# Zero products as fillers at the start, another order of loads and small products, another order at the end

## The chip, the cores and the metric

The kernel runs on one core of a Trainium2 chip. The metric is the device time of one execution in microseconds (us). TensorE (PE) multiplies matrices into PSUM, VectorE (DVE), ScalarE (ACT) and GpSimd (POOL) work on elements, SyncE (SP) issues DMAs; ACT can issue DMAs too. Each engine runs its own list of instructions in order, and semaphores tie the lists together.

## The reference

For 32 samples of 256 rows and 256 features, `x` passes through two residual steps (B = 32, S = D = 256, `cond` is one row of 256 per sample):

```
u  = gelu(cond @ W_proj + b_proj)
x1 = x + (u @ W_u)[:, None, :] + x @ W_e
Q1, K1 = rows of cond (equal for all positions), Q2 = x1 @ Wq2 + bq2, K2 = x1 @ Wk2 + bk2
V  = concat(cond, x1) @ Wv + bv
A  = softmax(Q2 K2^T / 16) - alpha * softmax(Q1 K1^T / 16)
out = x1 + A @ V
```

The softmax of the `cond` part is uniform, so it comes down to one number per sample; the `cond` part of V and `u @ W_u` are one column per sample.

## The kernel before, in words

All samples are held transposed, features on the 128 partitions. Products with float32 accuracy are made from operands split in a high and a low part (`_h`, `_l`, type fp32r): high x high, high x low and low x high, 12 matmuls of 256 columns for one 256x256x256 product. The inner functions of the TensorE block make one product each for sample i: `rows_of_x1(i)` (x1, into `o_ps`, from `x_h`/`x_l` and `w_h`/`w_l`, the weight W_e + 1), `queries(i)` (x1 times H = Wq2 Wk2^T, into `t_ps`), `values(i)` (into `v_ps`), `scores(i)` (into `s_ps`) and `mix(i)` (A v, added onto x1 in `o_ps`). Buffer numbers and digits are left out in the profile's names: `x_h` stands for `x_h` and `x1_h`, `a_exp` for `a1_exp`, `wv_in` for `wv1_in` and `wv2_in`.

The other engines follow each product: ACT writes the high part (`x1_high`, `t_high`, `v_high`, `a_high`) and DVE the low part (`x1_low`, `t_low`, `v_low`); POOL splits `x` itself and makes `a_low`. After the scores DVE takes the row maximum (`maximum`, `exponent_bias`), ACT the exponentials (`exponent`), DVE the reciprocal of the sums (`denominator`), ACT the normalised A (`normalise`); A is transposed on DVE in 32x32 blocks (`blocks`) and by a round trip through DRAM. For the last two samples TensorE transposes it instead (`transposes`, `last_transposes`). DVE adds `rowT` and writes the output tile (`output`), SP stores it.

The order of every engine is written out by hand. A step i of the main loop on TensorE is scores(i), mix(i-2), queries(i+1), values(i+1), rows_of_x1(i+2). Ahead of the loop stand the loads in SP's list, the small products with `cond` (`vector_product`: u, r, q1, k1, c, each 4 float32 matmuls of 32 columns, which the profile counts as 8; h0 with 1 column), the product H (float32, line 389), rows_of_x1(0) and (1), queries(0), values(0) and `sums`. `keep_warm` puts 128-column transposes of the identity into `v_ps` between them. On DVE `heads_of_cond`, `uniform_softmax` and `p1_columns` work on the small products' results.

Of the kernel before, what the change touches and what calls it, by code (L numbers as in the profile page):

```python
# [10 lines left out]
P = 128  # L11


def build(nc, x_columns, we_rows, wu_rows, wp_rows, wq1_rows, wk1_rows, wq2_columns, wk2_columns, wv1_rows, wv2_rows,
# [12 lines left out]
    NX, NO, NP, NV = 4, 3, 4, 3  # L27
# [3 lines left out]
    with ExitStack() as ctx:  # L31
# [22 lines left out]
        ident = sb("ident", [P, P])  # L54
        ones = sb("ones", [P, P])
# [65 lines left out]
        prep_pe = {n: sem("pe_" + n) for n in ("u", "r", "h", "h0", "heads", "sums")}  # L121
# [15 lines left out]
        av_done, o_done = sem("av_done"), sem("o_done")  # L137

# [10 lines left out]
        last_ps = (s_ps[:, 0, :], t_ps[:, 0, :])  # L149
# [10 lines left out]
        WARM_UP = 7  # L160

        @block.sync
        def _(sp):
            def load(j):

                if j >= NX:
                    sp.wait_ge(xs_done, j - NX + 1)
                sp.dma_start(x_col[:, j % NX], x_columns[j]).then_inc(x_loaded[j % NX], 16)

            sp.dma_start(wp_in[:], wp_rows).then_inc(ld["wp"], 16)  # L170
            sp.dma_start(wu_in[:], wu_rows).then_inc(ld["wu"], 16)
# [44 lines left out]
            for i in range(B - 4, B - 1):  # L216
# [40 lines left out]
        def _(pe):  # L257
# [29 lines left out]
            def queries(i):  # L287

                n = i % 2
                for e in range(DT):  # L290
                    c0 = slice(e * P, (e + 1) * P)
                    split_product(t_ps[:, e, :],
                                  [(h_h[:, c, c0], x1_h[:, n, c, :]) for c in range(DT)]
                                  + [(h_h[:, c, c0], x1_l[:, n, c, :]) for c in range(DT)], start=(e == 0))
                if i == 0:
                    pe.wait_ge(prep_sb["hl"], DT)
                for e in range(DT):
                    c0 = slice(e * P, (e + 1) * P)
                    last = split_product(t_ps[:, e, :], [(h_l[:, c, c0], x1_h[:, n, c, :]) for c in range(DT)], start=False)
                last.then_inc(t_done, 1)  # L300
# [76 lines left out]
            keep_warm(3)  # L377
# [3 lines left out]
            keep_warm(5)  # L381
# [9 lines left out]
            pe.wait_ge(ld["bias"], 16)  # L391
            vector_product(h0_ps, wk2T_in, biasT[:, :, BROW["bq2"]:BROW["bq2"] + 1]).then_inc(prep_pe["h0"], 1)

            pe.wait_ge(prep_sb["hh"], DT)
            pe.wait_ge(x1l_done, 1)
            queries(0)
            pe.wait_ge(xs_done, 2)
            rows_of_x1(1)
# [13 lines left out]
            pe.wait_ge(prep_sb["c"], 1)  # L412
# [3 lines left out]
            for i in range(B - 2):  # L416
                scores(i)
                if i >= 2:
                    mix(i - 2)
                pe.wait_ge(x1l_done, i + 2)  # L420
# [5 lines left out]
                if i == 1:  # L426
                    pe.wait_ge(prep_sb["sums"], 1)
# [19 lines left out]
        def _(act):  # L447
# [87 lines left out]
            last.then_inc(a_done, 1)  # L535
            a_high(B - 3)
            v_high(B - 1)
            act.wait_ge(at_done, 1)
            copy(a_h[:, (B - 2) % 2], t_ps[:]).then_inc(ah_done, 1)
# [3 lines left out]
                       scale=r_den[:, 0:1]).then_inc(a_done, 1)  # L543
            act.wait_ge(at_done, 2)
            copy(a_h[:, (B - 1) % 2, 0, :], last_ps[0]).then_inc(ah_done, 1)

        @block.vector
        def _(dve):
# [50 lines left out]

            dve.wait_ge(ident_made, 1)  # L600
# [107 lines left out]
            output(B - 3)  # L708
            output(B - 2)
# [60 lines left out]
```

## Time and profile before

| | |
|---|---|
| time, median of 3 runs (lowest to highest) | 254.09 us (253.60 to 254.83) |
| the profiled execution: time, span | 253.47 us, 251.7 us |
| busy share of the span: PE, DVE, ACT, POOL | 97%, 65%, 61%, 49% |
| the chain that ended last, by engine | PE 92%, DVE 4%, ACT 1%, DMA 1% |

The span runs from the first to the last instruction that the profile shows; the profiled execution's time is 1.77 us longer. The chain is followed back from the last instruction, at each step to what released it. In a timeline a row gives the start, the duration of the group, the engine, the line, what is written from what, the count, and in brackets the idle time of the engine before it and what ended it. Matmuls overlap, so the pace of TensorE is read from start to start of two rows, not from durations.

### The profile page before, as it was taken

How to read it: one execution, taken by the hardware profiler on the slowest of the kernel's cores; microseconds unless marked ns; L12 is line 12 of the kernel's file. 1: busy time of each engine (PE TensorE's matmuls, PEld its weight loads, DVE VectorE, ACT ScalarE, POOL GpSimd, SP SyncE). 2: the span in 40 equal slices, each digit the busy share in tenths (PEclk: the TensorE clock that was granted, in tenths of full speed). 3: DMA queues.
4: the chain of work that ended last, by engine and by line, in shares of the span. 5: the costliest groups of instructions: out<-in, count | busy, mean ns of one | idle time of the engine just before them, and what ended most of it. 6: DMA issues, size and time to landing. Idle time of an engine off the chain costs nothing.

```text
span 251.7 us, 5492 instructions
## 1 busy us (share of the span) xinstructions
PE 244.7 (97%) x2003; PEld 242.4 (96%) x2003; DVE 164.8 (65%) x383; ACT 154.3 (61%) x395; POOL 122.4 (49%) x104
## 2 busy tenths in 40 slices
PE   6999999999999999999999999999999999999993
PEld 5999899999999999999999999999999999999993
DVE  0566766666667766676677766666677666766674
ACT  3442567776666667766666677766666677666660
POOL 2951445554666544445666444456665444452220
PEclk9999999999999999999999999999999999999999
DMA  6900135555354544554453544545434444433213
GB/s 209 378 6 0 62 113 163 168 164 136 87 168 162 160 145 156 168 159 137 128 172 113 163 149 159 167 126 169 132 123 159 151 152 169 147 103 129 83 44 125
DMA packets 32714, 35.26 MB, mean 140 GB/s; under 512 B 4016, under 2 KB 19632, under 8 KB 32688
## 3 DMA queue, kind: packets, MB, share of 16 engines
q1 hardware_dynamic: 32400, 34.88, 43.2%
q8 instruction: 16, 0.26, 0.4%
q14 instruction: 10, 0.08, 0.1%
q10 hardware_dynamic: 288, 0.04, 0.1%
HBM read 18.65 MB, written 16.25 MB: 139 GB/s over the span
## 4 chain that ended last, share of the span: by engine, by line
PE 92%; DVE 4%; ACT 1%; DMA 1%; issue 0%; DVEq 0%; ACTq 0%
PE o_ps L269 35%; PE v_ps L269 18%; PE t_ps L269 18%; PE s_ps L269 17%; PE o_ps L263 2%; DMA condT<-in_cond_columns 1%; PE s_ps L263 1%; PE v_ps L348 1%; PE v_ps L389 1%; DVE x_l L554 1%; DVE neg_max L579 1%; DVE o_sb L598 1%; ACT a_cut L496 0%; ACT e_nat L486 0%; DVE t_l L561 0%
## 5 line engine op out<-in xcount | busy, mean ns | idle before, releaser
L237 POOL TENSOR_TENSOR a_l<-a_keys,a_h 128x512 fp32r<-128x512 f32 x30 | 39.0, 1299 | 101.6 <-ACT a_h L481 101.6
L486 ACT ACTIVATE e_nat<-s_ps,exp_bias 128x256 f32<-128x256 f32 x64 | 29.8, 471 | 65.9 <-DVE exp_bias L588 65.9
L245 POOL TENSOR_TENSOR x_h<-x_col,zeros 128x512 fp32r<-128x512 f32 x32 | 41.8, 1306 | 14.6 <-PE o_ps L269 10.4
L574 DVE STREAM_TRANSPOSE a_blocks<-a_cut 128x512 f32<-128x512 f32 x30 | 21.3, 712 | 34.9 <-ACT a_cut L496 34.9
L247 POOL TENSOR_TENSOR x_l<-x_col,x_h 128x512 fp32r<-128x512 f32 x32 | 41.5, 1296 | 2.5
L554 DVE SCALAR_TENSOR_TENSOR x_l<-o_ps,rT,x_h 128x256 fp32r<-128x256 f32 x64 | 28.0, 479 | 15.5 <-ACT x_h L466 15.5
L496 ACT ACTIVATE a_cut<-e_nat,neg_alpha_p,r_den 128x256 f32<-128x256 f32 x60 | 32.8, 594 | 7.1 <-DVE r_den L592 7.1
L466 ACT ACTIVATE x_h<-o_ps,rT 128x256 fp32r<-128x256 f32 x64 | 26.9, 473 | 6.8 <-PE o_ps L269 3.7
L561 DVE SCALAR_TENSOR_TENSOR t_l<-t_ps,h0T,t_h 128x256 fp32r<-128x256 f32 x64 | 28.0, 479 | 2.1 <-ACT t_h L472 1.8
L472 ACT ACTIVATE t_h<-t_ps,h0T 128x256 fp32r<-128x256 f32 x64 | 26.2, 458 | 1.4 <-PE t_ps L269 1.4
L269 PE MATMUL t_ps<-x_h,h_h 128*128 128x256 f32 x128 | 25.8, 283 | 1.0 <-DVE x_l L554 1.0
L269 PE MATMUL o_ps<-a_h,v_h 128*128 128x256 f32 x128 | 25.7, 282 | 0.7 <-DVE a_h L711 0.7
L269 PE MATMUL o_ps<-x_l,w_h 128*128 128x256 f32 x128 | 26.1, 286 | 0.0
L269 PE MATMUL v_ps<-wv_l,x_h 128*128 128x258 f32 x128 | 26.1, 286 | 0.0
L269 PE MATMUL o_ps<-x_h,w_h 128*128 128x256 f32 x128 | 26.0, 285 | 0.0
L269 PE MATMUL v_ps<-wv_h,x_h 128*128 128x258 f32 x128 | 26.0, 284 | 0.0
L269 PE MATMUL s_ps<-x_h,t_h 128*128 128x256 f32 x128 | 25.8, 283 | 0.0
L269 PE MATMUL v_ps<-wv_h,x_l 128*128 128x258 f32 x128 | 25.8, 282 | 0.0
L269 PE MATMUL s_ps<-x_l,t_h 128*128 128x256 f32 x128 | 25.7, 282 | 0.0
L269 PE MATMUL t_ps<-x_l,h_h 128*128 128x256 f32 x128 | 25.5, 280 | 0.0
L269 PE MATMUL o_ps<-a_h,v_l 128*128 128x256 f32 x128 | 25.3, 279 | 0.0
L567 DVE TENSOR_TENSOR v_l<-v_ps,v_h 128x512 fp32r<-128x512 f32 x32 | 21.8, 681 | 0.8 <-ACT v_h L477 0.8
(102 smaller groups left out, 533.5 us busy)
## 6 DMA issues: line engine op xcount, KB each, us to landing
x_col<-in_x_columns SPq DMA_DIRECT2D x32, 256.0 KB, 3.1
out<-o_sb SPq DMA_DIRECT2D x31, 256.0 KB, 3.2
a_dram<-a_blocks SPq DMA_DIRECT2D x30, 256.0 KB, 2.0
a_keys<-a_dram SPq DMA_DIRECT2D x120, 64.0 KB, 2.0
wv_in<-in_wv_rows SPq DMA_DIRECT2D x2, 256.0 KB, 5.4
wk2T_in<-in_wk_columns SPq DMA_DIRECT2D x1, 257.0 KB, 4.6
wp_in<-in_wp_rows SPq DMA_DIRECT2D x1, 256.0 KB, 2.8
wu_in<-in_wu_rows SPq DMA_DIRECT2D x1, 256.0 KB, 3.3
```

What stands on the lines that cost most here:

```text
L237: nc.gpsimd.tensor_tensor(a_l[:, i % 2].rearrange("p k (s b j) -> p (k s) b j", s=ST, b=QB), keys_of(i), a_h[:, i % 2].bitcast(F32).rearra ...
L245: nc.gpsimd.tensor_tensor(x_h[:, j % 2], x_col[:, j % NX], zeros[:], ALU.add).then_inc(xh_done, 1)
L247: nc.gpsimd.tensor_tensor(x_l[:, j % 2], x_col[:, j % NX], x_h[:, j % 2].bitcast(F32), ALU.subtract).then_inc(xs_done, 1)
L269: last = mm(dst, l, r, start=(start and n == 0), stop=(n == len(terms) - 1), skip_group_check=True)
L466: last = activation(x1_h[:, i % 2, t, :], o_ps[:, i % NP, t, :], ACT.Identity, bias=rT[:, t, i:i + 1])
L472: last = activation(t_h[:, i % 2, e, :], t_ps[:, e, :], ACT.Identity, bias=h0T[:, e:e + 1])
L486: last = activation(e_nat[:, s, :], s_ps[:, s, :], ACT.Exp, bias=exp_bias[:, s:s + 1], accum_out=den[:, s:s + 1])
L496: last = activation(a_cut[:, :, :, s, :].rearrange("p q k j -> p k q j"), e_nat[:, s, :].rearrange("p (k q j) -> p k q j", k=DT, q=QB), AC ...
L554: last = stt(out=x1_l[:, i % 2, t, :], in0=o_ps[:, i % NP, t, :], scalar=rT[:, t, i:i + 1], in1=x1_h[:, i % 2, t, :].bitcast(F32), op0=ALU ...
L561: last = stt(out=t_l[:, i % 2, e, :], in0=t_ps[:, e, :], scalar=h0T[:, e:e + 1], in1=t_h[:, i % 2, e, :].bitcast(F32), op0=ALU.add, op1=AL ...
L567: tt(v_l[:, i % NV], v_ps[:, :, 0:D], v_h[:, i % NV].bitcast(F32), ALU.subtract).then_inc(vl_done, 1)
L574: nc.vector.transpose(a_blocks[:, i % 2].rearrange("p q e -> p (q e)"), a_cut[:].rearrange("p q k s j -> p (q k s j)")).then_inc(blocks_do ...
```

## The change

Start: `keep_warm` goes; instead `idle` multiplies a zeroed fp32r tile (256 columns) into `v_ps`, 11 times ahead of u and 5 times between u and r; nothing stands between r and rows_of_x1(0). SP's list loads x(0) second, W_e third and W_u fourth (before: W_u second, x(0) third, W_e fourth), and moves wq1, wk1, wv2 and wv1. q1 goes between H and queries(0), h0 and k1 behind queries(0), c behind scores(0). `queries` makes its four products with the high part first and waits for the low part of x1 only behind them. On DVE x1_low(1) goes behind `heads_of_cond`, and `p1_columns` ahead of the first `maximum`; on ACT the dummy exponential, which loads the table, goes behind the copy of `w_h`.

End: `v_h`/`v_l` have four buffers, not three, so that scores(31) can go ahead of mix(28), (29) and (30), and last_transposes(31) ahead of mix(30); they write into `v_ps`. DVE puts `v_low(31)` and `output(28)` behind `exponent_bias(31)` and ahead of `denominator(31)`. Outputs 29 and 30 are written by ACT, and ACT issues the store of the second half of output 31.

On TensorE, the start of the list before, with the transposes (line 348) between u (`s_ps<-condT,wp_in`), r (`o_ps<-uT,wu_in`) and the first rows of x1:

```order
L348 MATMUL v_ps<-ident 128x128 x7
L263 MATMUL s_ps<-condT,wp_in 128x32 x4
L348 MATMUL v_ps<-ident 128x128 x3
L263 MATMUL o_ps<-uT,wu_in 128x32 x4
L348 MATMUL v_ps<-ident 128x128 x5
L269 MATMUL o_ps<-x_h,w_h 128x256 x2
```

And the same place after the change, where `idle_in` is the tile of zeros:

```order
L355 MATMUL v_ps<-idle_in 128x256 x11
L268 MATMUL s_ps<-condT,wp_in 128x32 x4
L355 MATMUL v_ps<-idle_in 128x256 x5
L268 MATMUL o_ps<-uT,wu_in 128x32 x4
L274 MATMUL o_ps<-x_h,w_h 128x256 x2
```

The last transposes are gone, and the others are products of 256 columns.

On DVE, the list before around the first row maximum (`neg_max`); `c_col` to `a_diff` are `uniform_softmax`, `a_sum` to `a_row_sum` are `p1_columns`:

```order
L644 TENSOR_SCALAR c_col<-o_ps 128x1
L645 TENSOR_SCALAR a_neg<-o_ps 128x32
L647 SCALAR_TENSOR_TENSOR a_diff<-o_ps,a_neg 128x32
L567 TENSOR_TENSOR v_l<-v_ps,v_h 128x512
L579 TENSOR_REDUCE neg_max<-s_ps 128x2
L586 SCALAR_TENSOR_TENSOR neg_top<-neg_max,c_col,v_ps 128x2
L588 SCALAR_TENSOR_TENSOR exp_bias<-neg_top,c_col,v_ps 128x2
L652 TENSOR_SCALAR a_sum<-a_exp 128x32
L654 RECIPROCAL a_rec<-a_sum 128x32
```

After the change the same place reads:

```order
L658 TENSOR_SCALAR c_col<-o_ps 128x1
L659 TENSOR_SCALAR a_neg<-o_ps 128x32
L661 SCALAR_TENSOR_TENSOR a_diff<-o_ps,a_neg 128x32
L578 TENSOR_TENSOR v_l<-v_ps,v_h 128x512
L666 TENSOR_SCALAR a_sum<-a_exp 128x32
L668 RECIPROCAL a_rec<-a_sum 128x32
L671 SCALAR_TENSOR_TENSOR alpha_p<-a_exp,alpha_in,a_rec 128x32
L674 TENSOR_SCALAR neg_alpha_p<-alpha_p 128x32
L675 TENSOR_SCALAR a_row_sum<-alpha_p 128x32
L590 TENSOR_REDUCE neg_max<-s_ps 128x2
```

The five instructions of `p1_columns` now stand between `v_low(0)` and the maximum.

On DVE, the end of the list before, from `maximum(31)` to `a_nat` of sample 31, which the last transposes wait for:

```order
L579 TENSOR_REDUCE neg_max<-s_ps 128x2
L586 SCALAR_TENSOR_TENSOR neg_top<-neg_max,c_col,v_ps 128x2
L588 SCALAR_TENSOR_TENSOR exp_bias<-neg_top,c_col,v_ps 128x2
L704 TENSOR_TENSOR a_l<-t_ps,a_h 128x512
L592 RECIPROCAL r_den<-den 128x2
L707 TENSOR_SCALAR a_nat<-e_nat,r_den,neg_alpha_p 128x256
```

And after the change:

```order
L590 TENSOR_REDUCE neg_max<-s_ps 128x2
L597 SCALAR_TENSOR_TENSOR neg_top<-neg_max,c_col,v_ps 128x2
L599 SCALAR_TENSOR_TENSOR exp_bias<-neg_top,c_col,v_ps 128x2
L578 TENSOR_TENSOR v_l<-v_ps,v_h 128x512
L609 TENSOR_TENSOR o_sb<-o_ps,rowT 128x512
L603 RECIPROCAL r_den<-den 128x2
L719 TENSOR_SCALAR a_nat<-e_nat,r_den,neg_alpha_p 128x256
L721 TENSOR_TENSOR a_l<-t_ps,a_h 128x512
```

`a_l` of sample 30 went behind the reciprocal, and `v_low(31)` and `output(28)` came ahead of it.

The diff, cut to its core:

```diff
-    NX, NO, NP, NV = 4, 3, 4, 3
+    NX, NO, NP, NV = 4, 3, 4, 4
...
+        idle_in = sb("idle_in", [P, S], F32R)
...
-        last_ps = (s_ps[:, 0, :], t_ps[:, 0, :])
+        last_ps = (v_ps[:, 0, 0:S], v_ps[:, 1, 0:S])
...
-        WARM_UP = 7
+        IDLE_FIRST, IDLE_SECOND = 11, 5
...
             sp.dma_start(wp_in[:], wp_rows).then_inc(ld["wp"], 16)
-            sp.dma_start(wu_in[:], wu_rows).then_inc(ld["wu"], 16)
             load(0)
             sp.dma_start(we_in[:], we_rows).then_inc(ld["we"], 16)
+            sp.dma_start(wu_in[:], wu_rows).then_inc(ld["wu"], 16)
...
-            for t in range(DT):
-                sp.wait_ge(o_done, B + t)
-                sp.dma_start(out[B - 1][:, t, :], o_sb[:, (B - 1) % NO, t, :]).then_inc(o_stored[(B - 1) % NO], 16)
+            for i in range(B - 3, B - 1):
+                sp.wait_ge(o_by_act, i - (B - 4))
+                sp.dma_start(out[i], o_sb[:, i % NO]).then_inc(o_stored[i % NO], 16)
+            sp.wait_ge(o_last, 1)
+            sp.dma_start(out[B - 1][:, 0, :], o_sb[:, (B - 1) % NO, 0, :]).then_inc(o_stored[(B - 1) % NO], 16)
...
+                pe.wait_ge(x1h_done, i + 1)
+                for e, c0 in enumerate(halves):
+                    split_product(t_ps[:, e, :], [(h_h[:, c, c0], x1_h[:, n, c, :]) for c in range(DT)], start=(e == 0))
+                pe.wait_ge(x1l_done, i + 1)
+                for e, c0 in enumerate(halves):
+                    split_product(t_ps[:, e, :], [(h_h[:, c, c0], x1_l[:, n, c, :]) for c in range(DT)], start=False)
...
-            def keep_warm(n):
+            def idle(n):
                 for _ in range(n):
-                    nc.tensor.transpose(v_ps[:, 1, 0:P], ident[:], ident[:])
+                    mm(v_ps[:, 1, 0:S], idle_in[:, 0:P], idle_in[:])
...
-            pe.wait_ge(ident_made, 1)
-            keep_warm(WARM_UP)
-
+            pe.wait_ge(idle_made, 1)
+            idle(IDLE_FIRST)
...
-            keep_warm(3)
+            idle(IDLE_SECOND)
             pe.wait_ge(prep_sb["u"], 1)
             pe.wait_ge(ld["wu"], 16)
             vector_product(r_ps, wu_in, uT).then_inc(prep_pe["r"], 1)
-            keep_warm(5)
...
-            vector_product(k1_ps, wk1_in, condT)
-            pe.wait_ge(ld["wv1"], 16)
-            vector_product(c_ps, wv1_in, condT).then_inc(prep_pe["heads"], 1)
+            vector_product(k1_ps, wk1_in, condT).then_inc(prep_pe["heads"], 1)
...
                 scores(i)
+                if i == 0:
+                    pe.wait_ge(prep_sb["sums"], 1)
+                    pe.wait_ge(ld["wv1"], 16)
+                    vector_product(c_ps, wv1_in, condT).then_inc(prep_pe["c"], 1)
                 if i >= 2:
                     mix(i - 2)
-                pe.wait_ge(x1l_done, i + 2)
                 queries(i + 1)
...
             queries(B - 1)
-            mix(B - 4)
...
             scores(B - 1)
+            mix(B - 4)
             transposes(B - 2)
             mix(B - 3)
+            last_transposes(B - 1)
             mix(B - 2)
-            last_transposes(B - 1)
             mix(B - 1)
...
-            activation(warm[:, 1:2], ident[:, 0:1], ACT.Exp)
             act.wait_ge(prep_sb["w"], 1)
             copy(w_h[:], we_in[:]).then_inc(prep_sb["wh"], 1)
+            activation(warm[:, 1:2], ident[:, 0:1], ACT.Exp)
...
+            for i in range(B - 3, B - 1):
+                act.wait_ge(av_done, i + 1)
+                act.wait_ge(o_stored[i % NO], 16 * (i // NO))
+                for t in range(DT):
+                    last = activation(o_sb[:, i % NO, t, :], o_ps[:, i % NP, t, :], ACT.Identity, bias=rowT[:, t, i:i + 1])
+                last.then_inc(o_by_act, 1)
+            act.wait_ge(o_last, DT)
+            act.dma_start(out[B - 1][:, 1, :], o_sb[:, (B - 1) % NO, 1, :]).then_inc(o_stored[(B - 1) % NO], 16)
...
             heads_of_cond()
+            x1_low(1)
             uniform_softmax()
+            v_low(0)
+            p1_columns()
...
-                if i == 0:
-                    p1_columns()
                 if i == 1:
+                    c_of_cond()
                     rows()
...
-            output(B - 4)
-            v_low(B - 1)
             maximum(B - 1)
             exponent_bias(B - 1)
-            dve.wait_ge(ah_done, B - 1)
-            tt(a_l[:, (B - 2) % 2], t_ps[:], a_h[:, (B - 2) % 2].bitcast(F32), ALU.subtract).then_inc(al2_done, 1)
+            v_low(B - 1)
+            output(B - 4)
             denominator(B - 1)
```

## Rows read from the trace of the kernel before

**Rows 1.** Stretches: length, busy time PE, PEld, DVE, ACT, POOL; granted clock, DMA share, GB/s

```profile
8.00:10.00 2.00, 2.00 (x11) 1.92 (x11) 1.66 (x2) 0.31 (x1) 2.00 (x4) 1.00 1.04 395
...
34.20:234.18 199.98, 199.98 (x1683) 199.98 (x1682) 137.26 (x311) 131.30 (x338) 105.24 (x82) 1.00 0.46 146
```

**Rows 2.** Timeline of TensorE at the start

```profile
1.52 1.75 PE L348 MATMUL v_ps<-ident 128*128 128x128 f32 x7 [1.52 <-POOL ident L229]
...
3.72 1.91 PE L263 MATMUL s_ps<-condT,wp_in 128*128 128x32 f32 x8 [0.44 <-DMA condT<-in_cond_columns]
...
6.19 1.92 PE L263 MATMUL o_ps<-uT,wu_in 128*128 128x32 f32 x8
...
8.94 0.77 PE L269 MATMUL o_ps<-x_h,w_h 128*128 128x256 f32 x2
...
10.78 0.65 PE L269 MATMUL o_ps<-x_h,w_l 128*128 128x256 f32 x4
11.27 1.90 PE L389 MATMUL v_ps<-wk2T_in,wq2T_in 128*128 128x257 f32 x8
```

**Rows 3.** Timeline at the start: SP's second load, and who splits x(0) and W_e

```profile
1.17 0.42 SPq L171 DMA_DIRECT2D wu_in<-in_wu_rows  x1
...
6.05 1.26 POOL L245 TENSOR_TENSOR x_h<-x_col,zeros 128x512 fp32r<-128x512 f32 x1 [3.97 <-DMA x_col<-in_x_columns]
...
6.62 1.04 DVE L604 TENSOR_TENSOR we_in<-we_in,ident 128x128 f32<-128x128 f32 x2 [6.62 <-DMA we_in<-in_we_rows]
...
7.39 1.40 POOL L247 TENSOR_TENSOR x_l<-x_col,x_h 128x512 fp32r<-128x512 f32 x1
...
7.70 0.62 ACT L462 CAST w_h<-we_in 128x512 fp32r<-128x512 f32 x1
```

**Rows 4.** DMA issues: executions, KB, median us from issue to landing

```profile
wu_in<-in_wu_rows SPq DMA_DIRECT2D x1, 256.0 KB, 3.3
```

**Rows 5.** Timeline of TensorE: c, values(0), sums, and later scores(2)

```profile
18.46 1.06 PE L263 MATMUL o_ps<-condT,wv_in 128*128 128x32 f32 x8
19.35 0.49 PE L269 MATMUL v_ps<-wv_h,x_h 128*128 128x258 f32 x2
...
20.90 0.58 PE L414 MATMUL o_ps<-heads,ones 128*128 128x33 f32 x4
...
34.20 0.44 PE L269 MATMUL s_ps<-x_h,t_h 128*128 128x256 f32 x2
```

**Rows 6.** Timeline of DVE around the first row maximum

```profile
21.91 0.68 DVE L567 TENSOR_TENSOR v_l<-v_ps,v_h 128x512 fp32r<-128x512 f32 x1
23.02 0.69 DVE L579 TENSOR_REDUCE neg_max<-s_ps 128x2 f32<-128x512 f32 x1 [0.43 <-PE s_ps L269]
...
24.20 0.17 DVE L652 TENSOR_SCALAR a_sum<-a_exp 128x32 f32<-128x32 f32 x1
...
25.18 0.17 DVE L661 TENSOR_SCALAR a_row_sum<-alpha_p 128x32 f32<-128x32 f32 x1
...
32.07 0.17 DVE L592 RECIPROCAL r_den<-den 128x2 f32<-128x2 f32 x1 [0.70 <-ACT e_nat L486]
```

**Rows 7.** Timeline of all engines at the end

```profile
236.18 0.50 PE L269 MATMUL t_ps<-x_h,h_h 128*128 128x256 f32 x2 [0.41 <-DVE x_l L554]
...
238.25 0.84 ACT L472 ACTIVATE t_h<-t_ps,h0T 128x256 fp32r<-128x256 f32 x2
...
240.55 0.40 PE L269 MATMUL s_ps<-x_h,t_h 128*128 128x256 f32 x2
...
242.18 0.69 DVE L579 TENSOR_REDUCE neg_max<-s_ps 128x2 f32<-128x512 f32 x1
...
244.54 0.17 DVE L592 RECIPROCAL r_den<-den 128x2 f32<-128x2 f32 x1 [0.49 <-ACT e_nat L486]
...
245.48 0.30 PE L343 MATMUL s_ps<-ident,a_nat 128*128 128x128 f32 x1
...
246.82 0.48 PE L269 MATMUL o_ps<-a_h,v_h 128*128 128x256 f32 x2 [0.71 <-DVE a_h L711]
```

More of the change, by code:

```diff
@@ L120, in build @@
         pad_made = sem("pad_made")
-        prep_pe = {n: sem("pe_" + n) for n in ("u", "r", "h", "h0", "heads", "sums")}
+        prep_pe = {n: sem("pe_" + n) for n in ("u", "r", "h", "h0", "heads", "sums", "c")}
         prep_sb = {n: sem("sb_" + n) for n in ("w", "wh", "wl", "u", "r", "hh", "hl", "h0", "c0", "vh", "vl", "w2h", "w2l", "q1", "heads",
@@ L137, in build @@
         av_done, o_done = sem("av_done"), sem("o_done")
+        o_by_act, o_last = sem("o_by_act"), sem("o_last")
+        idle_made = sem("idle_made")
         def pieces(bank):
@@ L215, in _ @@
             load_keys(BY_DMA - 1)
-            for i in range(B - 4, B - 1):
+            for i in range(B - 4, B - 3):
                 store_out(i)
-            for t in range(DT):
-                sp.wait_ge(o_done, B + t)
-                sp.dma_start(out[B - 1][:, t, :], o_sb[:, (B - 1) % NO, t, :]).then_inc(o_stored[(B - 1) % NO], 16)
+            for i in range(B - 3, B - 1):
[3 more added lines that the diff above has]
+            sp.dma_start(out[B - 1][:, 0, :], o_sb[:, (B - 1) % NO, 0, :]).then_inc(o_stored[(B - 1) % NO], 16)
             for n in range(NO):
@@ L289, in queries @@
                 n = i % 2
[L290 to L294, printed above, removed]
+                halves = [slice(e * P, (e + 1) * P) for e in range(DT)]
+                pe.wait_ge(x1h_done, i + 1)
[4 more added lines that the diff above has]
+                    split_product(t_ps[:, e, :], [(h_h[:, c, c0], x1_l[:, n, c, :]) for c in range(DT)], start=False)
                 if i == 0:
                     pe.wait_ge(prep_sb["hl"], DT)
-                for e in range(DT):
-                    c0 = slice(e * P, (e + 1) * P)
+                for e, c0 in enumerate(halves):
                     last = split_product(t_ps[:, e, :], [(h_l[:, c, c0], x1_h[:, n, c, :]) for c in range(DT)], start=False)
@@ L337, in last_transposes @@
             def last_transposes(i):
-                pe.wait_ge(al2_done, 1)
+                pe.wait_ge(vl_done, B)
+                pe.wait_ge(bias_done, B)
                 for s in range(ST):
@@ L390, in _ @@
                 last.then_inc(prep_pe["h"], 1)
[L391 to L398, printed above, removed]
             pe.wait_ge(prep_sb["r"], 1)
@@ L401, in _ @@
             vector_product(q1_ps, wq1_in, condT)
+            pe.wait_ge(prep_sb["hh"], DT)
+            queries(0)
+            pe.wait_ge(ld["bias"], 16)
+            vector_product(h0_ps, wk2T_in, biasT[:, :, BROW["bq2"]:BROW["bq2"] + 1]).then_inc(prep_pe["h0"], 1)
             pe.wait_ge(ld["wk1"], 16)
-            vector_product(k1_ps, wk1_in, condT)
-            pe.wait_ge(ld["wv1"], 16)
-            vector_product(c_ps, wv1_in, condT).then_inc(prep_pe["heads"], 1)
+            vector_product(k1_ps, wk1_in, condT).then_inc(prep_pe["heads"], 1)
+            pe.wait_ge(xs_done, 2)
+            rows_of_x1(1)
             pe.wait_ge(pad_made, 1)
@@ L411, in _ @@
             pe.wait_ge(prep_sb["heads"], 1)
-            pe.wait_ge(prep_sb["c"], 1)
             for c in range(DT):
@@ L426, in _ @@
                 if i == 1:
-                    pe.wait_ge(prep_sb["sums"], 1)
+                    pe.wait_ge(prep_sb["c"], 1)
                 if i >= 2:
@@ L432, in _ @@
             scores(B - 2)
-            pe.wait_ge(x1l_done, B)
             queries(B - 1)
-            mix(B - 4)
             pe.wait_ge(vl_done, B - 1)
@@ L535, in _ @@
             last.then_inc(a_done, 1)
+            v_high(B - 1)
             a_high(B - 3)
-            v_high(B - 1)
-            act.wait_ge(at_done, 1)
-            copy(a_h[:, (B - 2) % 2], t_ps[:]).then_inc(ah_done, 1)
             exponent(B - 1)
@@ L543, in _ @@
                        scale=r_den[:, 0:1]).then_inc(a_done, 1)
+            act.wait_ge(at_done, 1)
+            copy(a_h[:, (B - 2) % 2], t_ps[:]).then_inc(ah_done, 1)
             act.wait_ge(at_done, 2)
             copy(a_h[:, (B - 1) % 2, 0, :], last_ps[0]).then_inc(ah_done, 1)
+            for i in range(B - 3, B - 1):
[6 more added lines that the diff above has]
+            act.dma_start(out[B - 1][:, 1, :], o_sb[:, (B - 1) % NO, 1, :]).then_inc(o_stored[(B - 1) % NO], 16)
         @block.vector
@@ L598, in output @@
                 tt(o_sb[:, i % NO], o_ps[:, i % NP], rowT[:, :, i:i + 1].to_broadcast([P, DT, S]), ALU.add).then_inc(o_done, 1)
+            nc.vector.memset(idle_in[:].bitcast(F32), 0.0).then_inc(idle_made, 1)
             dve.wait_ge(ident_made, 1)
@@ L624, in _ @@
             t_low(0)
-            x1_low(1)
             def heads_of_cond():
@@ L636, in heads_of_cond, with c_of_cond @@
                 last.then_inc(prep_sb["heads"], 1)
+            def c_of_cond():
+                dve.wait_ge(prep_pe["c"], 1)
                 for t in range(DT):
@@ L678, in _ @@
                     x1_low(i + 1)
-                else:
-                    v_low(0)
                 maximum(i)
                 exponent_bias(i)
-                if i == 0:
-                    p1_columns()
                 if i == 1:
+                    c_of_cond()
                     rows()
@@ L707, in _ @@
             ts(a_nat[:, 1, 1, :], e_nat[:, 1, :], r_den[:, 1:2], neg_alpha_p1[:, B - 1:B], ALU.mult, ALU.add).then_inc(a2_done, 1)
-            output(B - 3)
-            output(B - 2)
+            dve.wait_ge(ah_done, B - 1)
+            tt(a_l[:, (B - 2) % 2], t_ps[:], a_h[:, (B - 2) % 2].bitcast(F32), ALU.subtract).then_inc(al2_done, 1)
             dve.wait_ge(at_done, 2)
@@ L716, in _ @@
             last.then_inc(al2_done, 1)
+            i = B - 1
             dve.wait_ge(av_done, B)
-            dve.wait_ge(o_stored[(B - 1) % NO], 16 * ((B - 1) // NO))
+            dve.wait_ge(o_stored[i % NO], 16 * (i // NO))
             for t in range(DT):
-                ts(o_sb[:, (B - 1) % NO, t, :], o_ps[:, (B - 1) % NP, t, :], rowT[:, t, B - 1:B], None, ALU.add).then_inc(o_done, 1)
+                ts(o_sb[:, i % NO, t, :], o_ps[:, i % NP, t, :], rowT[:, t, i:i + 1], None, ALU.add).then_inc(o_last, 1)
 _BIASES = ["L0_cond_b_proj", "L1_cond_bq1", "L1_cond_bk1", "L1_cond_bq2", "L1_cond_bk2", "L1_cond_bv"]
```

6 lines of the change are left out of this document (3 added, 3 removed).

## The prediction

> **What bounds the kernel now.** I read the busy table first: TensorE is busy for 97% of the span, so I asked for its busy time between scores(2) and scores(30). There it is busy in 199.98 of 199.98 us [rows 1]. Those are 28 samples of five products, 199.98 / 28 / 5 = 1.43 us each at the pace of the loop. The change leaves this stretch the same products, so time can be won only ahead of 34.20 and behind 234.18. For both I read the timelines of all engines, and for the start the landing of the loads.
>
> At the start the reader is to see two things. First, TensorE's pace. From 8.94 to 10.78 it starts eight products of 256 columns, 0.23 us each; from 10.78 to 11.27 it starts four, 0.12 each [rows 2]. The columns are the same, so the first eight run at the low level (1.2 GHz; 256 columns would take 0.213) and the others at the high one (2.4 GHz). The granted clock of the stretch from 8 to 10 is given as 1.00, as in the loop [rows 1], so it doesn't show the low level, and the starts decide. Small products agree: r makes 8 passes in 1.92 us [rows 2], c makes 8 in 19.35 - 18.46 = 0.89 [rows 5]. Second, rows_of_x1(0) at 8.94 starts just behind its operands: POOL has x(0) split at 7.39 + 1.40 = 8.79, ACT has w_h at 8.32 [rows 3].
>
> Behind 234.18 TensorE stands three times: ahead of queries(31) for the low part of x1, ahead of the last transposes at 245.48, and 0.71 us ahead of mix(31) at 246.82 [rows 7].
>
> **The change, part by part.** The sum is made against the profiled execution, 253.47 us (span 251.7 and 1.77 around it); the median of the runs is 254.09.
>
> *Loads.* W_u, second before, was issued at 1.17 and landed 3.3 later, at 4.47 [rows 3, 4]. Now x(0) is second: POOL starts at 4.47 and not 6.05 and ends 2.74 later (6.05 to 8.79), at 7.21. W_e is third, where x(0) landed at 6.05: from DVE's start to the end of w_h it took 1.70 (6.62 to 8.32), so w_h is there at 7.75. W_u is fourth and lands when W_e did, 6.62 [rows 3]. If one of them lands no earlier than now, rows_of_x1(0) starts at 8.35 instead, 0.6 worse. The other loads move by a place or two and are used only behind H; I take 0. On ACT the table load now follows w_h: it fitted between 6.19 and 7.70 before [rows 2, 3], and now has from 7.75 to the end of rows_of_x1(0) at 9.23, so 0, with no more than a tenth if it is late.
>
> *Fillers.* Eleven at 0.23 take 2.5 us and end near 3.7, where u starts anyway at 3.72 for cond. Five behind u (5.63) end by 6.78 at the low level, W_u comes at 6.62. So they cost at most 0.16. What they buy is the clock. No row shows a product of zeros. If the high level is there from r on, r takes 0.89 and ends at 7.51, and rows_of_x1(0) starts for w_h, at 7.80, and takes 1.43: it ends at 9.23. Before, H started at 11.27. That is **-2.04**. If the fillers do nothing, u ends at 5.63, fillers at 6.78, r at 8.70 and rows_of_x1(0) after its 2.33 of now at 11.03: only -0.24. Between these I take the first, because in this trace 1.84 us of products ahead of the rise were enough after 4.8 us of small products and transposes, and the fillers alone are 2.5 us of products.
>
> The transposes of before, 15 from 1.52 on, did not lift the clock by 8.94 [rows 2]. The Trainium skill ("TensorE: Matmul & The Clock Gate", Part 4: PE-mode transpose) says why: a transpose on TensorE doesn't count as busy for the clock in the way a product does. By that rule the exchange alone moves the rise forward, and the first sum holds; by the row alone it could as well have been the duration that lacked, and -0.24 stays possible. No run here shows products of zeros.
>
> *Small products.* Between the start of H (11.27) and `sums` (20.90) before stand rows_of_x1(1), queries(0), values(0) and h0, q1, k1, c. Now c, 0.89, is gone from there, and q1 and h0 change places (equal passes, so queries(0) waits as long behind H as before): **-0.89** [rows 2, 5]. c comes back behind scores(0). From the first row maximum to scores(2), 23.02 to 34.20, a chain of DVE and ACT takes 11.18 [rows 5, 6]. TensorE has seven products and c in it, 7 x 1.43 + 0.89 = 10.9, and starts them before that maximum, so c is covered; uncovered it costs 0.89 again. Its two small instructions on DVE fall into the 0.70 idle ahead of r_den at 32.07 [rows 6].
>
> *p1_columns.* Before, these five instructions ran beside sample 0's exponentials. Now they stand ahead of its maximum: v_low(0) ends at 22.59, they take 24.20 to 25.35 = 1.15, so the maximum comes at 23.74 where it came at 23.02 [rows 6]: **+0.72**. Queued behind it is the whole chain to scores(2). It is 0 if DVE is earlier by that much; I take 0.72, since DVE's work ahead of it follows `sums` in both.
>
> Start: -2.04 - 0.89 + 0.72 = -2.21 at scores(2).
>
> *The end*, on the clock of before. Queries(31) begins with the high part at 235.6 and meets the low part at 236.18; values(31) follows, and without mix(28) ahead of it is through near 238.8. Scores(31) then waits for t_high(31), which ACT gives at 238.25 + 0.84 = 239.09; before it was at 240.55 [rows 7]. From its start to the row maximum it took 1.63 (240.55 to 242.18), so 240.73. Behind the maximum and the two small steps (1.18, 23.02 to 24.20 [rows 6]) now v_low(31) and output(28), 0.68 each as v_low(0) of the same size [rows 6], stand ahead of the reciprocal: 240.73 + 1.18 + 1.36 = 243.27, where the exponentials alone would have let it go 2.36 behind the maximum, 243.09. From the reciprocal to the last transposes 0.94 (244.54 to 245.48): 244.21. TensorE is ready earlier (239.1, three products, and 0.4 for transposes: 243.8). ACT's a_h(30) now stands behind a_nat(31), which ends just ahead of the transposes, near 244.1, and takes 0.62 like w_h [rows 3]: mix(30) starts at 244.8 and mix(31) 1.43 later at 246.23, where it started at 246.82. DVE's pieces for mix(31) lie beside mix(30). **-0.59**. If the wait of 0.4 ahead of the last transposes and that for a_h(30) closed, it would be -1.1; if ACT's new order holds a_h back by its 0.62, it is 0. The store of output 30 comes later than before and nearer to the last two; I take 0, at most one issue of 0.4. That ACT issues a half saves nothing, since SP was free for it. The fourth buffer costs nothing.
>
> Sum: -2.21 - 0.59 = -2.80, and 253.47 - 2.80 = **250.7**.
>
> **Rivals.**
> 1. *The zeros don't lift the clock* (the change doesn't do what its title says). It rises 1.84 us into rows_of_x1(0) as now: +1.80, so 252.5. For it: 8.94 to 10.78 is the only rise that the trace shows, and small products with gaps (u, r) lie between fillers and x1.
> 2. *The same, and the rise comes later than in the traced execution.* The runs of before lie between 253.60 and 254.83; if that 1.23 is the moment of the rise, the profiled one was among the lucky ones, and the change would give 252.5 to 253.7; I write 253.3. The Trainium skill (same page, Part 1: The HAM clock gate) speaks against counting on a certain moment: the number of slow products differs between runs of one kernel, since the monitor doesn't start with it. By that rule the median is worth more than my one execution, 253.3 and not 252.5; the spread of the three runs agrees, a second profile isn't there.
> 3. *The clock rises early and falls again* (the slower side). Behind the first fillers come u, 1 us of five fillers, a wait for W_u and r, all thin. If it falls there and stays low, everything from 7.80 on takes twice as long, and half of the low stretch is lost. Against the 2.8 won and the 1.9 from 253.47 to the slower bound (254.09 + 0.5% is 255.36), it decides from a loss of 4.7, that is low from 7.8 to 17.2; low until 18.5 gives 256.0. Against it: once up, at 10.78, the clock stayed through h0, q1, k1 and c, which are as thin.
> 4. *DVE and ACT set the start anyway*: the loads land as now (+0.6) and the chain takes c too (+0.9): 252.2.
>
> **How the numbers follow.** Chances: forecast 0.60, the first rival 0.17, the second 0.12, the third 0.05, the fourth 0.06. Faster and slower are counted beyond 0.5% of the median, 1.27 us, about what a measurement of this kernel can tell from no change: below 252.82 is faster. The forecast and the fourth rival are, and of the first most, 0.14: 0.80. The second and the rest of the first are the same: 0.15. Slower 0.05. The forecast's own range is 249.6 (end -1.1, p1_columns hidden) to 251.8 (loads no earlier, end 0). To leave out no more than 2 in 10 it reaches over the first rival and part of the second: 249.6 to 253.1.
>
> **What would show it.** In the timeline after: starts of rows_of_x1(0) 0.12 apart from the first one on, near 7.8; scores(2) near 32.0; DVE's a_sum ahead of the first neg_max, which waits for nothing on TensorE; mix(31) 0.6 earlier against scores(30). Wrong would be starts 0.23 apart at rows_of_x1(0), a scores(2) behind 33.5, or stalls of TensorE between scores(2) and scores(30).

## The result, and the profile after

| | before | after |
|---|---|---|
| time, median of 5 runs (lowest to highest), us | 254.09 (253.60 to 254.83) | 252.67 (252.23 to 253.48) |
| the profiled execution: time, span, us | 253.47, 251.7 | 253.48, 251.6 |
| busy share: PE, DVE, ACT, POOL | 97%, 65%, 61%, 49% | 98%, 65%, 62%, 49% |

The ratio is 0.9944, its interval 0.9920 to 0.9968: 1.42 us faster, where 3.39 had been forecast against the median. The profiled execution of after is the slowest of its five, the one of before was faster than all of the runs shown. Executions more than 1.5% above the fastest of the same kernel don't enter a ratio, here and below. The two traces end at the same time (spans of 251.6 and 251.7), so what the change won has to be read stage by stage.

The timeline of TensorE at the start after the change (start, duration, engine, line, what is written from what, count, idle time before and what ended it):

```profile
1.19 2.71 PE L355 MATMUL v_ps<-idle_in 128*128 128x256 f32 x11 [1.19 <-DVE idle_in L611]
3.88 1.92 PE L268 MATMUL s_ps<-condT,wp_in 128*128 128x32 f32 x8
5.61 1.41 PE L355 MATMUL v_ps<-idle_in 128*128 128x256 f32 x5
6.82 1.75 PE L268 MATMUL o_ps<-uT,wu_in 128*128 128x32 f32 x8
8.38 0.77 PE L274 MATMUL o_ps<-x_h,w_h 128*128 128x256 f32 x2
...
10.23 1.05 PE L274 MATMUL o_ps<-x_h,w_l 128*128 128x256 f32 x4
11.08 3.23 PE L394 MATMUL v_ps<-wk2T_in,wq2T_in 128*128 128x257 f32 x8
14.15 0.97 PE L268 MATMUL o_ps<-condT,wq_in 128*128 128x32 f32 x8
...
21.12 0.53 PE L414 MATMUL o_ps<-heads,ones 128*128 128x33 f32 x4
...
23.00 0.97 PE L268 MATMUL o_ps<-condT,wv_in 128*128 128x32 f32 x8
...
34.85 0.50 PE L274 MATMUL s_ps<-x_h,t_h 128*128 128x256 f32 x2
```

The reader is to divide the distances between starts by the counts. The twelve products of rows_of_x1(0) start 0.225 apart (8.38 to 11.08), all at the low pace. H takes 3.07 (11.08 to 14.15), where it took 1.74 before (11.27 to 13.01). At the low pace it would be twice 1.74, so it lost 1.33. Slow products lose half of their time, so the clock rose about 2 x 1.33 = 2.7 into H, near 13.7. Before, it rose at 10.78 [rows 2]. The trace shows no idle time of TensorE between 1.19 and 13.7, and sixteen fillers did not bring the rise forward in this execution.

The other engines at the start in the timeline after, POOL first:

```profile
4.50 1.27 POOL L250 TENSOR_TENSOR x_h<-x_col,zeros 128x512 fp32r<-128x512 f32 x1 [2.42 <-DMA x_col<-in_x_columns]
...
5.85 1.41 POOL L252 TENSOR_TENSOR x_l<-x_col,x_h 128x512 fp32r<-128x512 f32 x1
```

ACT, same view:

```profile
5.83 0.47 ACT L460 ACTIVATE uT<-s_ps,biasT 128x32 f32<-128x32 f32 x2 [2.67 <-PE s_ps L268]
6.19 0.62 ACT L463 CAST w_h<-we_in 128x512 fp32r<-128x512 f32 x1
```

DVE, same view:

```profile
23.75 0.68 DVE L590 TENSOR_REDUCE neg_max<-s_ps 128x2 f32<-128x512 f32 x1
```

x(0) is split at 7.26 and w_h is there at 6.81 ([rows 3]: 8.79 and 8.32), so rows_of_x1(0), at 8.38, no longer waits for its operands but for r and the fillers ahead of it. The row maximum of sample 0 has no idle time ahead of it any more; in [rows 6] it waited 0.43 for TensorE.

The timeline of the end after, on TensorE (scores(30) is the first row, scores(31) the second, mix(30) and mix(31) the last two):

```profile
234.88 0.40 PE L274 MATMUL s_ps<-x_h,t_h 128*128 128x256 f32 x2
...
239.83 0.50 PE L274 MATMUL s_ps<-x_h,t_h 128*128 128x256 f32 x2
...
244.89 0.63 PE L350 MATMUL v_ps<-ident,a_nat 128*128 128x128 f32 x4
245.36 0.48 PE L274 MATMUL o_ps<-a_h,v_h 128*128 128x256 f32 x2
...
246.87 0.40 PE L274 MATMUL o_ps<-a_h,v_h 128*128 128x256 f32 x2
```

ACT, the high part of t(31):

```profile
238.94 0.84 ACT L475 ACTIVATE t_h<-t_ps,h0T 128x256 fp32r<-128x256 f32 x2
```

DVE, the row maximum and the reciprocal of sample 31:

```profile
241.57 0.69 DVE L590 TENSOR_REDUCE neg_max<-s_ps 128x2 f32<-128x512 f32 x1 [0.89 <-PE s_ps L274]
...
243.96 0.15 DVE L603 RECIPROCAL r_den<-den 128x2 f32<-128x2 f32 x1
```

From scores(30) to mix(31) it is 246.87 - 234.88 = 11.99; before 246.82 - 234.18 = 12.64 [rows 1, 7]: -0.65. The stretch from scores(2) to scores(30) after, with columns as in [rows 1], is full as before:

```profile
34.85:234.88 200.03, 200.03 (x1682) 200.03 (x1682) 137.29 (x311) 131.10 (x338) 105.20 (x82) 1.00 0.48 146
```

The stages add up: H ends 1.14 later (14.15 against 13.01), c's leaving and the small products give -0.92 up to `sums`, the way to the row maximum +0.51, from there to scores(2) -0.08: +0.65 at scores(2). The end gives -0.65 back.

### The profile page after: what moved, and what is told of

Read it like the earlier page. It is cut to its first block, busy times and chain, and to the rows that moved or that the text cites. A ratio compares the mean times of both kernels' runs of the same rounds, so it can differ in the third digit from the quotient of the medians.

```text
span 251.6 us, 5498 instructions
## 1 busy us (share of the span) xinstructions
PE 247.0 (98%) x2004; PEld 244.5 (97%) x2004; DVE 162.3 (65%) x382; ACT 155.3 (62%) x399; POOL 122.1 (49%) x104
## 4 chain that ended last, share of the span: by engine, by line
PE 95%; DVE 3%; ACT 1%; issue 0%; DVEq 0%; ACTq 0%
PE o_ps L274 36%; PE v_ps L274 18%; PE t_ps L274 17%; PE s_ps L274 17%; PE v_ps L355 2%; PE o_ps L268 1%; PE v_ps L394 1%; PE s_ps L268 1%; DVE v_l L578 0%; ACT a_cut L499 0%; ACT e_nat L489 0%; DVE t_l L572 0%; DVE x_l L565 0%; DVE a_blocks L585 0%; PE v_ps L350 0%
## 5 line engine op out<-in xcount | busy, mean ns | idle before, releaser
L590 DVE TENSOR_REDUCE neg_max<-s_ps 128x2 f32<-128x512 f32 x32 | 21.8, 681 | 0.9 <-PE s_ps L274 0.9
L274 PE MATMUL o_ps<-x_h,w_l 128*128 128x256 f32 x128 | 20.9, 286 | 0.0
```

Of the source, the lines that this page charges most:

```text
L274: last = mm(dst, l, r, start=(start and n == 0), stop=(n == len(terms) - 1), skip_group_check=True)
L590: nc.vector.tensor_reduce(neg_max[:], s_ps[:], AX.X, ALU.max, negate=True).then_inc(max_done, 1)
```

## The experiments

The theory (A): products of zeros do not lift the clock. The rival (B): they do, but 2.5 us of them, with u and r (products of 32 columns, thin for short) behind, are not enough. In each run the moment of the rise is read from starts.

**Forty zeros.** The fillers wait until W_proj has landed, as the weights of the next run must.

```diff
-        IDLE_FIRST, IDLE_SECOND = 11, 5
+        IDLE_FIRST, IDLE_SECOND = 40, 5
...
+            dve.wait_ge(ld["wp"], 16)
```

> The changed kernel with 40 instead of 11 products of zeros ahead of u, begun only when W_proj has landed, near 3.7 us (for the same start as the next kernel). One look: from which filler on do they start 0.11 to 0.12 us apart and no longer 0.215? Theory A (a product of zeros is no activity for the clock): all 40 at 0.215, 8.6 us in all, and u still 0.24 per pass. Theory B (zeros count like any product, but 2.4 us of them and then the thin u and r were too little): the pace changes somewhere in the 40, at the latest some 7 us behind the first, and u, r and rows_of_x1(0) run at the high level from their first instruction. Theory C (only products of the real stage lift it): as A, and also in the next kernel.

Measured 255.07 (one run). TensorE by stretches of one us (columns as in [rows 1]; behind PE's busy time the products that touch the stretch, so that one across a border counts in both):

```profile
5.00:6.00 1.00, 1.00 (x6) 1.00 (x6) 0.39 (x2) 0.00 (x0) 0.92 (x2) 1.00 0.88 302
6.00:7.00 1.00, 1.00 (x7) 1.00 (x6) 0.11 (x1) 0.00 (x0) 1.00 (x1) 1.00 1.04 324
7.00:8.00 1.00, 1.00 (x11) 1.00 (x10) 0.00 (x0) 0.00 (x0) 0.33 (x3) 1.00 0.97 369
8.00:9.00 1.00, 1.00 (x11) 1.00 (x10) 0.00 (x0) 0.00 (x0) 0.00 (x0) 1.00 1.07 408
```

The count goes from 6 or 7 to 11: the rise is near 7.1, 3.1 behind the first filler at 3.97, amid nothing but zeros. Theory A falls. And u, r and rows_of_x1(0) behind them keep the high pace, in the timeline of TensorE of this run:

```profile
10.12 0.97 PE L268 MATMUL s_ps<-condT,wp_in 128*128 128x32 f32 x8
10.93 0.84 PE L355 MATMUL v_ps<-idle_in 128*128 128x256 f32 x5
11.65 1.08 PE L268 MATMUL o_ps<-uT,wu_in 128*128 128x32 f32 x8
12.57 0.49 PE L274 MATMUL o_ps<-x_h,w_h 128*128 128x256 f32 x2
```

So the thin products don't throw a clock down that is up, which was rival 3.

**Forty products of weights.** The same with half of W_proj in place of zeros.

```diff
-            nc.vector.memset(idle_in[:].bitcast(F32), 0.0).then_inc(idle_made, 1)
+            nc.vector.tensor_copy(idle_in[:], wp_in[:, 0, :]).then_inc(idle_made, 1)
```

> As the kernel with 40 zeros, but the filler tile is a copy of half of W_proj, so the same products with real numbers. Theory A: the pace changes within the 40, at the latest some 7 us behind the first, where it does not for zeros. Theory B: it changes within the 40 in both kernels. Theory C: all 40 at 0.215 here too.

Measured 256.13 (one run). The forty start at 3.95, and u behind them at 11.23. At 0.22 and 0.12 each, about 25 of them were slow: the rise is near 9.4, 5.5 behind the first. Real data do no better than zeros; that they did worse may be chance, with one execution of each.

**No fillers.**

```diff
-        IDLE_FIRST, IDLE_SECOND = 11, 5
+        IDLE_FIRST, IDLE_SECOND = 0, 0
```

> The changed kernel without any filler (0 and 0). If the 16 fillers do nothing for the clock (theories A and C, and B with too few of them): r can start at about 6.3 instead of 6.82, as soon as u and W_u are there, so rows_of_x1(0) starts up to 0.5 earlier, and the time is 252.2 to 252.7, the same as with them. If they bring the rise forward on most runs, taking them away costs what the low level costs in rows_of_x1(0) and H, 0.5 to 2 us: 253.2 to 254.7.

Measured 251.98 (251.77 to 253.4), ratio 0.9932 (0.9910 to 0.9955). That is not to be told from the changed kernel's 0.9944: the sixteen fillers are worth nothing that can be measured. The timeline of TensorE:

```profile
6.21 1.92 PE L268 MATMUL o_ps<-uT,wu_in 128*128 128x32 f32 x8 [0.56 <-ACT uT L460]
7.93 0.77 PE L274 MATMUL o_ps<-x_h,w_h 128*128 128x256 f32 x2
...
10.64 3.47 PE L394 MATMUL v_ps<-wk2T_in,wq2T_in 128*128 128x257 f32 x8
13.95 0.97 PE L268 MATMUL o_ps<-condT,wq_in 128*128 128x32 f32 x8
```

r goes as soon as u is there, 0.61 earlier than after the five fillers (6.82), and the clock rises in the last part of H, as with them: H takes 3.31, so it rose near 13.8.

**The end alone**, in the kernel before: four buffers for v, the three late products, the orders of ACT and DVE behind scores(30) and the stores.

```diff
-    NX, NO, NP, NV = 4, 3, 4, 3
+    NX, NO, NP, NV = 4, 3, 4, 4
...
-            mix(B - 4)
...
             scores(B - 1)
+            mix(B - 4)
```

> The kernel before with the change's end alone (scores(31) ahead of three mixes, last transposes ahead of mix(30), outputs 29 and 30 on ACT, four v buffers); the start is that of before. My sum for the end, -0.59: 253.5, and mix(31) 12.0 us behind scores(30) where it was 12.64. Rival: the later store of output 30 gives it back, 254.0, with mix(31) early and a longer stretch from it to the end than 4.9.

Measured 253.40, ratio 0.9974 (0.9952 to 0.9997), and from scores(30) to mix(31) 247.54 - 235.55 = 11.99, as in the full change. The end gives about 0.65 by itself.

The start of this kernel is that of before, so its profile (254.63) is also a second look at that start, in the timeline of TensorE:

```profile
9.52 0.77 PE L273 MATMUL o_ps<-x_h,w_h 128*128 128x256 f32 x2
...
12.21 2.38 PE L394 MATMUL v_ps<-wk2T_in,wq2T_in 128*128 128x257 f32 x8
14.43 0.95 PE L267 MATMUL s_ps<-biasT,wk2T_in 128*128 128x1 f32 x8
```

All twelve products of rows_of_x1(0) are slow here (0.224 apart), and H takes 2.22, 0.48 too much: the clock rose near 13.2, where it rose at 10.78 in the trace of before. rows_of_x1(0) itself starts 0.58 later than there, and POOL's split of x(0), which waits for its load, starts 0.57 later (6.62 for 6.05).

**p1_columns back, no fillers.**

```diff
-        IDLE_FIRST, IDLE_SECOND = 11, 5
+        IDLE_FIRST, IDLE_SECOND = 0, 0
...
-            p1_columns()
...
+                if i == 0:
+                    p1_columns()
```

> The changed kernel without fillers, and with p1_columns back behind sample 0's exponent_bias. My theory: the five instructions delay the first row maximum, and with it the chain to scores(2), by 0.5 to 0.6 (in the changed kernel the maximum came 2.63 behind the start of sums, in the kernel before 2.12); so neg_max at sums + 2.1, scores(2) 13.2 behind sums, and 251.4, 0.5 to 0.6 less than without fillers alone (251.98). Rival: TensorE with c behind scores(0) is then the bound, and only 0.2 or less is won, with scores(2) starting without a wait.

Measured 252.92 (251.4 to 254.05), ratio 0.9946 (0.9925 to 0.9967). In the trace neg_max comes 2.15 behind `sums`, where it came 2.62 behind without fillers alone (23.55 - 20.93); scores(2) gains 0.34 by it. The 251.4 that was expected was missed: in the time, 0.34 drowns in the spread.

**Twenty fillers.**

```diff
-        IDLE_FIRST, IDLE_SECOND = 11, 5
+        IDLE_FIRST, IDLE_SECOND = 20, 3
```

> The changed kernel with 20 and 3 products of zeros, not 11 and 5. Theory B (zeros lift the clock, 3.2 and 5.7 us behind the first in the two kernels with 40; 2.4 us are too few): 20 last 4.3 us, so the clock is up ahead of u in some executions and not in others. Where it is, u takes 0.97 and not 1.9, rows_of_x1(0) starts near 8.0 at 0.12 per product, and the time is 250.2 to 251.0; where it isn't, rows_of_x1(0) starts near 9.8 and the time is 253.5 to 254.3. Rival: the low level comes back in u or r as these are thin, and no execution is below 252.

Measured 250.64, ratio 0.9856 (0.9832 to 0.9881). The times fall into two groups: four of 250.30 to 250.76, of which alone the ratio is made, and 254.14 and 254.21. The profile caught 254.14, where all 20 fillers and rows_of_x1(0) were slow and the clock rose in H, near 14.1. (The 3.2 and 5.7 above are first readings of the 3.1 and 5.5 of the two runs with forty.)

**Forty transposes.** As with forty zeros, but the filler is the identity's transpose, which the kernel before used.

```diff
-                    mm(v_ps[:, 1, 0:S], idle_in[:, 0:P], idle_in[:])
+                    nc.tensor.transpose(v_ps[:, 1, 0:P], ident[:], ident[:])
```

> The changed kernel with 40 transposes of the identity, as the kernel before had them (128 columns, float32), in place of the first 11 products of zeros, begun when W_proj has landed; the second 5 are transposes too. If transposes are no activity for the clock, the 40 keep one pace (0.21 to 0.25 each, 8.4 to 10 us), u's passes behind them stand 0.24 apart, and the rise comes in rows_of_x1(0) or H. If they count like the zeros did, the pace changes within the 40 and u runs at 0.12 per pass.

Measured 255.68 (one run). Stretches of one us, columns as above:

```profile
7.00:8.00 1.00, 1.00 (x6) 1.00 (x5) 0.00 (x0) 0.00 (x0) 0.35 (x3) 1.00 1.06 354
8.00:9.00 1.00, 1.00 (x8) 1.00 (x7) 0.00 (x0) 0.00 (x0) 0.00 (x0) 1.00 1.03 383
9.00:10.00 1.00, 1.00 (x11) 1.00 (x10) 0.00 (x0) 0.00 (x0) 0.39 (x1) 1.00 1.06 402
```

The pace doubles near 8.9, 4.7 behind the first at 4.18, among transposes alone. So transposes as such did not keep the kernel before slow at its start. That there were so few of them between thin products, 7, 3 and 5, fits; no run shows it by itself.

**The changed kernel again.**

> The changed kernel once more, beside the others on one chip and for a second profile: 252.4 to 252.8, and 0.5 to 0.7 slower than without fillers, since the five fillers behind u hold r from 6.2 to 6.8 and the clock does not rise ahead of rows_of_x1(0). If the fillers do lift it in part of the executions, some times lie below 251.5 and this profile may show rows_of_x1(0) at 0.12 per product.

Measured 253.23, ratio 0.9933 (0.9901 to 0.9964). One execution took 458.88, the eleven others between 249.87 and 254.35, with one below 252. That one, 249.87, would fit a clock that rose among the fillers, but it was not profiled. The profiled one, 252.34, rises earlier than the first trace, in the timeline of TensorE:

```profile
8.51 0.77 PE L274 MATMUL o_ps<-x_h,w_h 128*128 128x256 f32 x2
...
11.22 2.05 PE L394 MATMUL v_ps<-wk2T_in,wq2T_in 128*128 128x257 f32 x8
13.11 0.97 PE L268 MATMUL o_ps<-condT,wq_in 128*128 128x32 f32 x8
...
33.82 0.51 PE L274 MATMUL s_ps<-x_h,t_h 128*128 128x256 f32 x2
```

H takes 1.89, 0.15 too much, so the clock rose about 0.3 into it, near 11.5. Against the first trace H ends 1.04 earlier, scores(2) comes 1.03 earlier, and the time is 1.14 less: the moment of the rise makes up nearly all of the difference between these two.

**A version that beats both.** Twenty fillers once more (the edit of the 20 and 3 above), and in another run 20 and 4 with rows_of_x1(0) ahead of r and p1_columns back.

> 20 and 3 products of zeros once more, on the same chip as the version beside it. Two groups of times again: 250.2 to 250.9 in about two executions of three, near 254.2 in the others. If the four of six were luck and the clock rises there as seldom as in the changed kernel (1 of 17 executions below 251), nearly all lie near 254.

Measured 250.58, ratio 0.9854 (0.9825 to 0.9883); five of its six executions took 250.20 to 250.75, one 254.09. This time the profile has a short one, 250.50; its timeline of TensorE:

```profile
1.19 4.49 PE L355 MATMUL v_ps<-idle_in 128*128 128x256 f32 x20 [1.19 <-DVE idle_in L611]
5.51 0.97 PE L268 MATMUL s_ps<-condT,wp_in 128*128 128x32 f32 x8
6.33 0.60 PE L355 MATMUL v_ps<-idle_in 128*128 128x256 f32 x3
7.04 1.08 PE L268 MATMUL o_ps<-uT,wu_in 128*128 128x32 f32 x8
7.96 0.48 PE L274 MATMUL o_ps<-x_h,w_h 128*128 128x256 f32 x2
...
9.45 1.90 PE L394 MATMUL v_ps<-wk2T_in,wq2T_in 128*128 128x257 f32 x8
11.19 0.97 PE L268 MATMUL o_ps<-condT,wq_in 128*128 128x32 f32 x8
...
31.88 0.51 PE L274 MATMUL s_ps<-x_h,t_h 128*128 128x256 f32 x2
```

The twenty take 4.32 (5.51 - 1.19), where they took 4.43 in the profile of 254.14, so the rise lies in the last one or two of them, and u already has 0.97. In the two runs together 9 of 12 executions took 250.2 to 250.8 and 3 took 254.1 to 254.2; the mean of the twelve is 251.4. In the one long execution that was profiled the rise missed the fillers and u, and came in H.

```diff
-        IDLE_FIRST, IDLE_SECOND = 11, 5
+        IDLE_FIRST, IDLE_SECOND = 20, 4
...
-            pe.wait_ge(prep_sb["u"], 1)
-            pe.wait_ge(ld["wu"], 16)
-            vector_product(r_ps, wu_in, uT).then_inc(prep_pe["r"], 1)
...
             rows_of_x1(0)
+            pe.wait_ge(prep_sb["u"], 1)
+            pe.wait_ge(ld["wu"], 16)
+            vector_product(r_ps, wu_in, uT).then_inc(prep_pe["r"], 1)
```

> The changed kernel with 20 and 4 products of zeros, rows_of_x1(0) ahead of r, and p1_columns back behind exponent_bias(0). My theory: with 20 fillers the clock is up at u in about two executions of three, and then rows_of_x1(0) starts near 7.4 and the time is 250.2 to 250.8; where it is not, rows_of_x1(0) still starts near 7.6, since it no longer waits for u and r at the low level, and the time is 251.5 to 253 where 20 fillers alone gave 254.2. Median 250.3 to 250.9. Rival: r behind rows_of_x1(0) holds x1_high(0) and so queries(0) by its 0.9, and the fast executions get slower: none below 250.8.

Measured 250.85, ratio 0.9879 (0.9850 to 0.9908). Its six lie between 250.70 and 252.44: no long group in so few, and the short ones some 0.3 longer than those of the 20 and 3. In its profile (250.81) the clock is up at u, and TensorE waits for the low part of x(0):

```profile
5.22 0.97 PE L268 MATMUL s_ps<-condT,wp_in 128*128 128x32 f32 x8
...
7.82 0.47 PE L274 MATMUL o_ps<-x_h,w_h 128*128 128x256 f32 x2 [1.06 <-POOL x_l L252]
```

H follows behind r at 10.11, 0.66 later than in the 20 and 3, and scores(2) comes at 32.28, 0.40 later. From `sums` to scores(2) it takes 13.39, against 13.72 in the 20 and 3, which have p1_columns ahead of the maximum: the gain seen without fillers shows again. That its order avoids the long group is not shown by six executions.

## Why the prediction was wrong

It failed at the step *Fillers*, in the sentence "If the high level is there from r on, r takes 0.89", which carried most of the -2.04. The high level was there neither at r nor in rows_of_x1(0): in the profile H started at 11.08 where 9.23 was forecast, and lost 1.33 more by itself. The step took 2.5 us of products as enough, from the 1.84 us between the first product of x1 and the rise in the trace of before, and treated the 4.8 us of small products and transposes ahead of it as a lesser cause. The run of forty transposes shows that these alone lift the clock, so what stood ahead of the 1.84 could count; and in the other trace of that start it was 13.2 - 9.52 = 3.7, not 1.84. Uninterrupted fillers took 3.1, 5.5 and 4.7 in the long runs, and about 4 in the profiled short execution with 20 and 3; with eleven in place of twenty, one of 17 executions was as short as those. Eleven end after 2.7, then u, five fillers and r follow, and the rise came 5.4 behind the first product of x1 in one execution (3.0 in the other). Counted from the first product or transpose behind r, the rise came 2.9 to 5.9 later in every profile in which it lay in rows_of_x1(0) or H, whatever fillers stood ahead of r. So u and r seem to undo what the fillers ahead of them did; no run changed u or r alone, so that is not shown. What is shown is that eleven and five, so placed, are too few.

Point by point:

- *What bounds the kernel*: right. The loop took 200.03 for 199.98, and the time moved only ahead of it and behind it.
- *Loads*: right and better than said, operands at 7.26 and 6.81 (forecast 7.21 and 7.75). It could not show, since TensorE was busy with r until 8.38.
- *Fillers "cost at most 0.16"*: they end at 6.82, as forecast (6.78), but u is there at 6.30 (ACT's 5.83 + 0.47) and r could go then; without fillers it went at 6.21. The cost is 0.5 to 0.6. The term had W_u land at 6.62; it was issued at 2.11 and landed 4.1 later, near 6.2.
- *Zeros as such*: rival 1 had them without effect on the clock. That is wrong (forty zeros). That its 252.5 lies near the measured 252.67 is luck: it had the clock rise 1.84 into rows_of_x1(0), and in the traces it rose in H.
- *Small products* -0.89: measured -0.92. c behind scores(0) is covered: neg_max to scores(2) takes 11.10, forecast 11.18.
- *p1_columns* +0.72: measured +0.51, and 0.34 at scores(2) where it was undone. Mis-sized: from a_sum to neg_max the five took 1.06 (22.69 to 23.75), not 1.15, and they overlap with v_low(0), which ends at 22.77 only.
- *The end* -0.59: measured -0.65, in two kernels.
- *Rival 2*, that the traced execution of before was lucky, is borne out by the other trace of its start (rise near 13.2) and by the medians of before in later runs, 253.93 to 254.56, and should have had more weight. With the fillers' step at its "only -0.24" and the measured terms, -0.24 - 0.92 + 0.51 - 0.08 - 0.65 = -1.38; the medians moved by -1.42. From the profiled execution's 253.47 the same sum gives 252.09, 0.6 too low. How close -1.38 and -1.42 are is partly luck, since the -0.24 supposes the same early rise on both sides.

Where the clock did rise among the fillers, the forecast's own numbers came out: rows_of_x1(0) at 7.96 (forecast 7.80), H at 9.45 (9.23), scores(2) at 31.88 (32.0), 250.58 for 250.7. With twenty fillers u starts later (5.51 for 3.72) but runs at the high pace, which makes up for it. The mechanism was right, and the change supplies too little of it.

## What to carry to other kernels

When fillers are to lift the clock, check the pace of the first filler and the last, and of what follows them, before counting on it; fillers that end before the rise can only delay what they stand ahead of, as the five ahead of r did. Where runs of one kernel spread by more than the term in question, take the base from the median and profile more than one execution. A start that depends on the moment of the rise has groups of times rather than one time, and is worth designing for the worse group.

## What the runs showed of the hardware

- Transposes of the identity lift the clock: the pace doubled 4.7 us into forty of them, in one execution. The Trainium skill ("TensorE: Matmul & The Clock Gate", Part 4: PE-mode transpose) says that the high level doesn't engage for them, and the prediction drew on this. The measurement of these float32 transposes differs, and decides.
- Products of zeros lift it too, 3.1 us into forty, in one execution.
- The column of the granted clock doesn't show the low level at this start. From 8.50 to 10.50 in the profile after, amid products 0.21 to 0.29 apart, it is 1.00, so the starts have to be read:

```profile
8.50:10.50 2.00, 2.00 (x11) 2.00 (x11) 0.23 (x1) 0.00 (x0) 1.44 (x2) 1.00 0.96 353
```

- The moment of the rise differs between executions of one kernel: in the changed one near 13.7 and near 11.5. The Trainium skill (same page, Part 1: The HAM clock gate) says that the count of slow products differs from run to run, and these two traces agree: twelve slow products of rows_of_x1(0) and most of H in the one, the twelve and little of H in the other.
